# Second cross-attention: row maxima per head from two PSUM banks, logits in four banks

### What does this kernel compute?

```python
    def _L1_xattn_ref(q, kv, Wq, Wkv, Wc):
        N_HEAD = 16
        ...
        qp = jnp.einsum('bld,ed->ble', q, Wq)
        scores = jnp.einsum('bld,bmd->blm', qp, kv)
        idx = jnp.argmax(scores, axis=-1)
        mem = jnp.take_along_axis(kv, idx[..., None], axis=1)
        mkv = jnp.einsum('bld,ed->ble', mem, Wkv)
        mk, mv = jnp.split(mkv, 2, axis=-1)
        qh = qp.reshape(b, l, h, dh).transpose(0, 2, 1, 3)
        scale = 1.0 / np.sqrt(dh).astype(np.float32)
        logits = jnp.einsum('bhld,bmd->bhlm', qh, mk) * scale
        attn = jax.nn.softmax(logits, axis=-1)
        out = jnp.einsum('bhlm,bmd->bhld', attn, mv)
        out = out.transpose(0, 2, 1, 3).reshape(b, l, d)
        return jnp.einsum('bld,ed->ble', out, Wc)
```

### What does the change do?

Entries use banks 0 and 1 alone, one head in each. VectorE reduces each bank by itself, and each of the two semaphores for taken maxima now belongs to a bank and not to even or odd entries. An entry waits until the entry before it has been taken, bank by bank; transposes go to bank 0. The shifted logits of the first 44 units use banks 2 to 5 in turn, afterwards banks 0 to 5; each waits for the exponential of the last user of its bank.

```diff
         WIDE = 44
-        RING = (4, 5, 0, 1, 2, 3)
 
         def logits_bank(n):
 
-            return 4 + n % 2 if n < WIDE else RING[(n - WIDE) % len(RING)]
+            return 2 + n % 4 if n < WIDE else (n - WIDE) % 6
+
+        def bank_user(n):
+
+            return max((k for k in range(n) if logits_bank(k) == logits_bank(n)), default=None)
+
+        def entries_to(e, k):
+
+            return 2 * e - e // (PAIRS_G + 1) + k + 1
+
+        def pairs_to(e):
+
+            return e - e // (PAIRS_G + 1)
...
             def take_max(e):
 
                 g, i = e // (PAIRS_G + 1), e % (PAIRS_G + 1)
-                dve.wait_ge(s3_entry, e + 1)
-                bank = 2 * (e % 2)
-                dve.tensor_reduce(NMAX[:, g, i // 2, 2 * (i % 2):2 * (i % 2) + 2], PS[:, bank:bank + 2, :], AX.X, ALU.max,
-                                  negate=True).then_inc(s3_taken[e % 2], 1)
+                for k in range(2):
+                    at = 2 * (i % 2) + k
+                    dve.wait_ge(s3_entry, entries_to(e, k))
+                    dve.tensor_reduce(NMAX[:, g, i // 2, at:at + 1], PS[:, k, :], AX.X, ALU.max,
+                                      negate=True).then_inc(s3_taken[k], 1)
...
             def entry(e):
 
                 g, i = e // (PAIRS_G + 1), e % (PAIRS_G + 1)
-                bank = 2 * (e % 2)
-                if e >= 2:
-                    pe.wait_ge(s3_taken[e % 2], e // 2)
+                if e:
+                    pe.wait_ge(s3_taken[0], e)
                 if i < PAIRS_G:
                     t, pair = i // 2, i % 2
                     for k in range(2):
                         h = 4 * g + 2 * pair + k
-                        ins = pe.matmul(PS[:, bank + k, :], QST[0:96, h, t * P:(t + 1) * P], MKS[0:96, :],
-                                        start=True, stop=True)
+                        if k and e:
+                            pe.wait_ge(s3_taken[1], pairs_to(e))
+                        pe.matmul(PS[:, k, :], QST[0:96, h, t * P:(t + 1) * P], MKS[0:96, :],
+                                  start=True, stop=True).then_inc(s3_entry, 1)
                 else:
-                    pe.wait_ge(s3_taken[(e - 1) % 2], (e - 1) // 2 + 1)
+                    pe.wait_ge(s3_taken[1], pairs_to(e))
                     for t in range(NT):
-                        ins = pe.transpose(PS[0:4, bank, t * P:(t + 1) * P], NMAX[:, g, t, :], IDENT[:, :])
-                ins.then_inc(s3_entry, 1)
+                        ins = pe.transpose(PS[0:4, 0, t * P:(t + 1) * P], NMAX[:, g, t, :], IDENT[:, :])
+                    ins.then_inc(s3_entry, 1)
 
             def shifted(n):
 
                 g, m, j = n // 16, (n // 4) % 4, n % 4
                 if n % 16 == 0:
                     pe.wait_ge(s3_qst, 12 * 16 + 32 * (g + 1))
-                if n == WIDE + 2:
-                    for r in range(2):
-                        pe.wait_ge(s3_taken[r], ENTRIES // 2)
-                elif n >= WIDE + 6:
-                    pe.wait_ge(s3_p, n - 5)
-                elif 2 <= n < WIDE + 2:
-                    pe.wait_ge(s3_p, n - 1)
+                if n == WIDE:
+                    pe.wait_ge(s3_taken[0], ENTRIES)
+                    pe.wait_ge(s3_taken[1], pairs_to(ENTRIES))
+                user = bank_user(n)
+                if user is not None:
+                    pe.wait_ge(s3_p, user + 1)
                 pe.matmul(PS[:, logits_bank(n), :], MKS[0:98, m * P:(m + 1) * P], QST[0:98, 4 * g + j, :],
                           start=True, stop=True).then_inc(s3_logits, 1)
```

More of the change, by code:

```diff
@@ L1661, in s3_sp @@
                     else:
-                        sp.wait_ge(s3_taken[e % 2], e // 2 + 1)
+                        sp.wait_ge(s3_taken[0], e + 1)
                     sp.dma_start(QST[96 + r:97 + r, 4 * g:4 * g + 4, :], SHIFT[0:4, g, r, :]).then_inc(s3_qst, 16)
@@ L1768, in shift_hi @@
                 e = shift_entry(g)
-                act.wait_ge(s3_entry, e + 1)
-                act.activation(SHIFT[0:4, g, 0, :], PS[0:4, 2 * (e % 2), :], ACT.Copy,
+                act.wait_ge(s3_entry, entries_to(e, 0))
+                act.activation(SHIFT[0:4, g, 0, :], PS[0:4, 0, :], ACT.Copy,
                                scale=1.0 / MSHIFT).then_inc(s3_row_hi, 1)
@@ L1898, in shift_lo @@
                 dve.wait_ge(s3_row_hi, g + 1)
-                dve.scalar_tensor_tensor(out=SHIFT[0:4, g, 1, :], in0=PS[0:4, 2 * (e % 2), :], scalar=1.0 / MSHIFT,
+                dve.scalar_tensor_tensor(out=SHIFT[0:4, g, 1, :], in0=PS[0:4, 0, :], scalar=1.0 / MSHIFT,
                                          in1=SHIFT[0:4, g, 0, :], op0=ALU.mult, op1=ALU.subtract
-                                         ).then_inc(s3_taken[e % 2], 1)
+                                         ).then_inc(s3_taken[0], 1)
             def weighted(g):
```

### Where does the old version spend its time?

How to read it: one execution, slowest core, us unless ns; L and a number is a source line. 1 busy time by engine, 2 the same in 40 slices (tenths; PEclk the granted TensorE clock), 3 DMA queues, 4 the chain that set the end, 5 groups by cost and what they waited for, 6 DMA issues and landing times.

```text
span 1058.9 us, 14579 instructions
## 1 busy us (share of the span) xinstructions
PE 1009.5 (95%) x4892; PEld 476.9 (45%) x4892; DVE 815.4 (77%) x1207; ACT 488.0 (46%) x721; POOL 404.0 (38%) x221
## 2 busy tenths in 40 slices
PE   7999999999999999999959999999999899988997
PEld 3444444444444444544424444444452254565453
DVE  3576666799999847576997599999876869477896
ACT  2355555576666766514682210011046624446363
POOL 5377787500000083100001376776417634282003
PEclk9999999999999999899979999999999999999998
DMA  6156455443354066502020364454300110000001
GB/s 227 64 187 203 153 194 168 161 163 119 122 195 141 19 238 238 199 0 100 1 80 1 117 230 180 157 227 144 90 7 2 51 33 1 1 2 1 2 1 40
DMA packets 41947, 112.70 MB, mean 106 GB/s; under 512 B 4624, under 2 KB 15408, under 8 KB 35760
## 3 DMA queue, kind: packets, MB, share of 16 engines
q1 hardware_dynamic: 38704, 101.13, 27.4%
q10 hardware_dynamic: 2880, 9.96, 2.9%
q0 software_dynamic: 320, 1.05, 0.4%
HBM read 103.18 MB, written 7.34 MB: 104 GB/s over the span
## 4 chain that ended last, share of the span: by engine, by line
PE 82%; DVE 12%; ACT 3%; issue 2%; POOL 1%; POOLq 0%; DVEq 0%; ACTq 0%
PE PS L280 6%; PE PS L281 6%; PE PS L282 6%; PE PS L907 5%; PE PS L908 5%; PE PS L1970 5%; PE PS L1969 5%; PE PS L909 5%; PE PS L1968 5%; PE PS L876 5%; PE PS L878 5%; PE PS L877 5%; PE PS L274 3%; DVE arena L1892 2%; PE PS L848 2%
## 5 line engine op out<-in xcount | busy, mean ns | idle before, releaser
L907 PE MATMUL PS<-arena 128*128 128x512 f16 x256 | 97.0, 379 | 0.3 <-DVE arena L795 0.2
L876 PE MATMUL PS<-arena 128*128 128x512 f16 x256 | 97.0, 379 | 0.0
L877 PE MATMUL PS<-arena 128*128 128x512 f16 x256 | 97.0, 379 | 0.0
L878 PE MATMUL PS<-arena 128*128 128x512 f16 x256 | 97.0, 379 | 0.0
L1968 PE MATMUL PS<-arena 128*128 128x512 f16 x256 | 97.0, 379 | 0.0
L1969 PE MATMUL PS<-arena 128*128 128x512 f16 x256 | 97.0, 379 | 0.0
L1970 PE MATMUL PS<-arena 128*128 128x512 f16 x256 | 97.0, 379 | 0.0
L909 PE MATMUL PS<-arena 128*128 128x512 f16 x256 | 97.0, 379 | 0.0
L908 PE MATMUL PS<-arena 128*128 128x512 f16 x256 | 97.0, 379 | 0.0
L280 PE MATMUL PS<-XT,arena 128*128 128x512 f16 x216 | 81.8, 379 | 3.4 <-DVE XT L315 3.1
L710 DVE TENSOR_TENSOR arena<-PS,arena 128x512 f32<-128x512 f32 x64 | 43.6, 681 | 52.4 <-ACT arena L587 51.6
(11 more groups left out here) (404 smaller groups left out, 2360.9 us busy)
## 6 DMA issues: line engine op xcount, KB each, us to landing
arena<-in_ctxT SPq DMA_DIRECT2D x32, 1024.0 KB, 6.0
arena<-in_ctx SPq DMA_DIRECT2D x16, 1024.0 KB, 5.3
arena<-in_w ACTq DMA_DIRECT2D x8, 1024.0 KB, 6.0
arena<-in_w SPq DMA_DIRECT2D x8, 1024.0 KB, 6.7
XN<-in_ffnGU SPq DMA_DIRECT2D x16, 384.0 KB, 3.4
XN<-in_WinT SPq DMA_DIRECT2D x16, 290.0 KB, 5.1
gu_hi<-arena SPq DMA_DIRECT2D x16, 192.0 KB, 3.4
gu_lo<-arena SPq DMA_DIRECT2D x16, 192.0 KB, 3.6
```

The lines of the kernel that those rows point to most:

```text
L876: pe.matmul(bank, CHI[:, b, e, cols], QHI[:, e, :], start=(e == 0), stop=False)
L877: pe.matmul(bank, CHI[:, b, e, cols], QLO[:, e, :], start=False, stop=False)
L878: ins = pe.matmul(bank, CLO[:, b, e, cols], QHI[:, e, :], start=False, stop=(e == DT - 1))
L907: pe.matmul(PS[:, t, :], PHI[:, j, cols], CHI[:, b, j, :], start=False, stop=False)
```

### What were the times without the change?

| what | value |
|---|---|
| time, median of 3 | 1060.42 us |
| profiled execution, its time | 1060.63 us |
| its span | 1058.9 us |
| TensorE busy | 1009.5 us (95%) |
| VectorE busy | 815.4 us (77%) |
| ScalarE busy | 488.0 us (46%) |
| GpSimd busy | 404.0 us (38%) |

### Faster or slower?

Slower: a run takes 1.5% more time than it did.

With the change the kernel took 1075.52 us, the median of 4 runs (1073.22 to 1078.06), against 1060.46 us before: a ratio of 1.0148, 95% interval 1.0119 to 1.0178. It is 15 us slower; the forecast was 5 us slower, and the time lies above its range.

What follows compares the result with a forecast made beforehand. It took the kernel as bound by in-order TensorE and VectorE in turn, the stage ending on VectorE. 1060.4 us plus 3 for the ramp and 2 for two groups gave about 1065.4 us, range 1060 to 1070.

Steps and rivals of the forecast that it cites:

- VectorE's chain of weights behind the last shift row: End of the stage: three weight blocks run back to back on VectorE, so delay of the last shift row delays the end.
- half the buffering costs 3 us up to the second shift row: Ramp: reducing, releasing and refilling a bank within one pair costs 0.2 us on each of some 16 entries, 3 us later.
- adjacent entries cost a group 3.2 us: Steady stretch: four times per group, two entries stand close together and each blocks TensorE by about 0.8 us, 3.2 us.
- The distances of 0.65 to 0.86 us: Steady stretch: claimed start-to-start time of entries one or two logits apart, where the pair needs 1.2 to 1.9 us.
- The further deduction for overlap: Two groups together: the net loss of about 3 us was lowered to 2 us for some overlap.
- four logits banks can give back 1.5 us in a group: Steady stretch: four logits banks return at most the 1.5 us per group that TensorE waits for ScalarE.
- The way to the other side: Steady stretch: ScalarE waits set the pace, VectorE slack swallows finer maxima, four banks gain 1.5 to 2 us; 1057.5 us, faster 0.15.

### Why the prediction had the direction and missed the size

In what follows an entry is a step of TensorE that writes two heads' logits, of which VectorE takes the row maxima; a shift row is what a group's maxima become when they are transposed and split in two float16 rows; the ramp is the stage up to the second shift row, and each of the two stretches between later shift rows is called a group.

The main cause: the change halves how far TensorE may run ahead with the entries whose row maxima VectorE takes. Before, two entries of two banks each were in flight; now it is one, and TensorE's list is in order, so each stopped entry also stops the logits behind it. The stage from the first entry to the last shift row grew from 53.3 to 68.9 us, by 15.6 us, and the kernel by 15.1 us. With more room for the entries (the transposed rows in a bank of their own, three banks for the heads, and dummy products, which nobody reads, at the start of the stage) the changed kernel took 1061.86 us, ratio 1.0013 (0.9996 to 1.0031).

Taken away one after another, the parts of the 15.6 us are (another order would share them out in another way: with the row's own bank first, the groups' part of the clock would go to it):

- 5.8 us, a lower clock of TensorE. It fell after TensorE had stopped for other engines: to a granted 0.50 (1.2 GHz) in the ramp, after idle gaps of 0.57 and 0.21 us before single products, and around the stops of 1.66 and 2.21 us at the shift rows, where stretches of 4 us averaged 0.69 and 0.75. With dummy products in those gaps and no wait changed, the clock stayed at 1.00 and the kernel took 1068.74 us. The Trainium skill, "TensorE: Matmul & The Clock Gate", section "What's actually happening", says that the throttled clock is the default and that activity releases it; the trace agrees, since nothing but dummy activity was added there.
- 3.3 us, the wait of the next entry for the shift row. With the row in a bank of its own besides, the stage fell from 63.06 to 59.74 us.
- 5.5 us, entries that stand close together and now wait for each other's maxima: 2.0 and 2.1 us in the two groups of 16 logits (17.1 against 15.1 and 15.0 us), and the rest in the ramp. A third bank for the heads took the groups from 17.1 to 15.5 us.
- 1.0 us, the maxima in 64 instructions in place of 32. Done alone in the old kernel, this made 1062.38 us, ratio 1.0008 (0.9993 to 1.0023).

Point by point, what the prediction said:

- That VectorE's chain of weights behind the last shift row passes any delay on to the end: right. From that row to the first output product it took 20.1 us before and 20.2 us after.
- That in the ramp half the buffering costs 3 us up to the second shift row (16 entries at 0.2 us): the sum was too small. The time to the second shift row grew from 23.2 to 29.0 us, by 5.8 us. Of this 2.7 us is the lower clock, which the prediction left out altogether; the other 3.1 us are near the forecast, in part by luck: 1.4 us are entries that wait for each other, 1.0 us the split maxima, and 0.6 us the wait for the shift row, which the forecast did not hold.
- That adjacent entries cost a group 3.2 us (four places at 0.8 us), and 1.7 us after the logits' gain of 1.5 us: the net is near, in part by luck. With the two other causes removed a group was 2.0 us longer than with the old buffering. But TensorE's waits for maxima came to 1.4 and 1.7 us a group there, none over 0.55 us, and the gain that was set against the 3.2 us did not show (next point). The distances of 0.65 to 0.86 us don't fit the trace either: in the kernel before, entries of maxima follow each other closely at three places of a group, 1.35, 1.16 and 0.66 us from start to start; the fourth place is the entry behind the transposed maxima. The further deduction for overlap, from 3 to 2 us over two groups, was wrong: it was 4.1 us.
- That four logits banks can give back 1.5 us in a group: this term was wrong. Back in two banks, the changed kernel took 1075.56 us and its groups 19.9 and 20.0 us, against 20.0 and 19.9 us with four. What stops TensorE there is an entry, and a free bank for the logit behind it is of no use.
- The step that failed most: the entry after a group's transposed maxima, and the clock behind it. Before, it went to the other pair of banks. Now it needs bank 0, which is free only after ScalarE and VectorE have split the row, and ScalarE comes to it only after an exponential later in its list. The sum priced every close pair alike, at 0.8 us for one maximum, and did not hold this stop of 1.66 and 2.21 us. With the lower clock behind it, it is about 2.9 us of the 4.9 us by which each group grew: with the row in its own bank alone the groups took 17.1 us in place of 20.0.
- The way to the other side (slack of VectorE swallows the finer maxima, four banks gain 1.5 to 2 us a group) had its first half right, as the split maxima alone show (1062.38 us, and no group longer), and fell on the second.

The Trainium skill, "Perfetto Trace Analysis", section "Optimization Strategy", reads one same gap, repeated on the engine that should be saturated, as a possible lack of PSUM for the next tile. The trace agrees: a gap of about 0.2 us before single entry products and one of 1.7 to 2.2 us behind the second and third shift rows come back in each group. A bank of its own for the row took the longer ones away, and a third bank for the heads took TensorE's waits for maxima from 4.3 to 0.4 us in the 50 us from 785 to 835 us.

### What carries over to other kernels?

When PSUM banks are moved from one user to another, go through every user of the smaller ring, the odd one out above all (here one transposed row in nine entries), and ask who frees its bank and where that stands in that engine's list: on an in-order engine its wait is everybody's. Banks are worth most where the producer is stopped by a slow or late consumer, and nothing where something else stops it first. A wait that TensorE didn't have before costs more than its length when the granted clock falls behind it: look at the clock by stretches of a few us, since the mean over the span (0.987 before, 0.977 after) hardly shows it.

### What did the runs show that was not expected?

At the start of the stage TensorE had been busy without a gap (173.56 of the 173.6 us before it in the old kernel), and yet two short stops, 0.57 and 0.21 us, were followed by 1.2 GHz for some microseconds: in the kernel with the row's own bank three fills took 1.49 us in place of 0.81, and the piece up to the first shift row 16.5 us, against 12.6 us with four fills (dummy products) behind the first entry. All three profiled kernels that have the two stops show the low clock in the ramp, and all three with the fills show 1.00. Useless products (four, three and twice six more) made the changed kernel 6.8 us faster. What decides whether a given stop lowers the clock stays open here. Its length alone doesn't: stops of 0.2 to 0.5 us between entries in the later groups left the clock at 1.00, and so did two stops of 1.1 us before the transposes of the first two shift rows in the kernel before:

```profile
783.77 0.60 PE L2038 MATMUL PS<-IDENT,arena 128*4 128x128 f32 x4 [1.10 <-DVE arena L1892]
794.89 0.60 PE L2038 MATMUL PS<-IDENT,arena 128*4 128x128 f32 x4 [1.09 <-DVE arena L1892]
```
